# A three-layer perceiver block: cross-attention's token statistics, self-attention's weight loads and one transposed copy put in another order

## The chip, the cores and the metric

One core of one Trainium2 chip. The metric is the device time of one launch in microseconds; the median of several runs is compared. The core has a matrix engine (TensorE, PE), three engines for elementwise work (VectorE or DVE, ScalarE or ACT, GpSimd or POOL) and SyncE (SP), which here only issues DMA transfers. Each engine works through its own list of instructions in order; they wait for each other on semaphores.

## The reference

Three layers, each added to the residual stream x of 16 sequences of 64 tokens, 256 features. Cut to what the change touches:

```python
x = x + xattn(layernorm(x), ctx, ctx, ...)      # ctx: 16 x 256 rows of 256
x = x + attn(layernorm(x), W_qkv, b_qkv, W_out, b_out)
x = x + ffn(layernorm(x), ...)                  # 8 experts, each takes its top 256 tokens

def xattn(Q, K, V, ...):                        # 8 heads of 32
    q = (norm(Q, pre_g, pre_b) @ Wq); k = (norm(K, pre_g, pre_b) @ Wk); v = V @ Wv
    A = softmax(clip(q k^T / 16))
    O = norm(A v, ln_g, ln_b)
    return O + gelu(O @ Wo)
```

`norm` is a layer norm with scale and shift. All is float32.

## The kernel before

The 1024 tokens are eight pairs of sequences, 128 rows each, one partition per token. Cross-attention is a pipeline of eight steps, one per pair (`xattn_step`), after an opening (`xattn_first`); `schedule` writes steps 0 and 1 and steps 6 and 7 out in full and lets a loop run steps 2 to 5. Self-attention and the experts follow with the same scheme. There is no scheduler: every engine has its own program, written by hand in the order in which it runs, and step n of an engine does work of pair n, of pair n+1 (`proj`: projections for the next step), of pair n-1 (`post`: its output) and of pair n+2 (`ahead`: statistics and loads). In steps 0 to 5 `ahead` is true, in step 6 `proj` and `post` are, in step 7 only `post`.

What one step does, by engine:

- TensorE: the first scores of pair n (L456), the transposed queries of n+1 (`zq_transpose`, L413), its value projection (`keys_values`, L393 to L395), the second scores, then transposes of the probabilities (L467) with the key projection of n+1 (L421 to L423) between them, the query projection (`query_project`, L433), the output projection of n-1 (L446) and at last the values of pair n (L479). The query projection also waits for `onT_set`, because it writes the PSUM bank in which the transposed output of n-1 lies until VectorE has copied it out (`evac_onT`, L845).
- VectorE: clips and row maxima of the scores (`row_max`, L839 and L841), scaling of the keys of n+1 by their reciprocal deviations (`scale_k`, L809), `evac_onT`, `evac_q` (L830: it spreads the queries over the heads into bdq, which the next scores read), then `query(n+2)` (L802: zq, the tokens of a pair normalized) and `ctx_stats(n+2)` (L792 to L797), then the norm of the output of pair n (L911 to L917).
- ScalarE: `ctx_high(n+2)` (L1221: the context rounded to the fast matmul type, from the loaded ctxT), evacuation of zq, exponentials (L1188), evacuations of values, probabilities and keys.
- GpSimd: the output norm of n-1, `ctx_low(n+2)` (L1422: what the rounding left over), `key_rstd(n+2)` (L1418).
- SyncE: `load_pair` (512 KB of context in either layout) and `spread_rstd` (a pair's reciprocal deviations to DRAM and back, so that they lie along a row). `load_pair(m)` waits for `ctx_stats` and `ctx_low` of pair m-2, whose buffers it fills, and is queued behind the spread of pair m-2.

To normalize tokens, `query_stats` (L850 to L857, VectorE) takes the mean and variance, and `query_rstd` (L1444 to L1449, GpSimd) makes the scale of the double layer norm from the variance, in six operations of which each waits for the one before. Pairs 0 and 1 have this done in the opening, pairs 2 to 7 in step 0. In the opening GpSimd also makes constants for the later stages, behind `ctx_low(1)`.

In step 6, which has no pair n+2 to prepare, VectorE begins self-attention: `residual(m)` (L924 to L929) adds a pair's cross-attention output to x and takes its statistics, GpSimd answers with a_rstd (L1540), `z_attn(m)` (L933) normalizes. GpSimd takes up a_rstd there only behind a wait for all of self-attention's weights, since it adds the bias bo at the same time. These weights are seven transfers (sw 768 KB, swo 256 KB, bv and bo 128 KB each, b1 32 KB, wg 8 KB, bqk 2 KB; 1.3 MB in all).

Of the kernel before, what the change touches and what calls it, by code (L numbers as in the profile page):

```python
# [41 lines left out]
def build(nc, t, h_dram, out):  # L42
    ctx = ExitStack()
    with ctx:
# [240 lines left out]
        def _(sp):  # L285
# [38 lines left out]
            load_pair(1, 1)  # L324
            sp.dma_start(x[:, 2:PAIRS, :], x_pairs[:, 2:PAIRS, :]).then_inc(x_in, 16)
            spread_rstd(0, 0)
            with sp.Fori(0, 3) as i:
                load_pair(2 * i + 2, 0)
                spread_rstd(2 * i + 1, 1)
                load_pair(2 * i + 3, 1)  # L330
                spread_rstd(2 * i + 2, 0)
            spread_rstd(PAIRS - 1, 1)
            sp.dma_start(sw[:, :, :, :], t["sw"].rearrange("w (c p) n -> p w c n", p=P)).then_inc(sw_in, 16)
            sp.dma_start(swo[:, :, :], t["swo"].rearrange("(c p) n -> p c n", p=P)).then_inc(sw_in, 16)
            sp.dma_start(wg[:, :, :], t["wg"].rearrange("(c p) n -> p c n", p=P)).then_inc(sw_in, 16)
# [1 line left out]
            for w, n in ((bv, "bv"), (bo, "bo")):  # L337
                sp.dma_start(w[:, :], t[n].rearrange("(a n) -> a n", a=1).to_broadcast([P, D])).then_inc(sw_in, 16)
            sp.dma_start(b1[:, :, :], t["b1"]).then_inc(b1_in, 16)

            def load_expert(e, u):

# [431 lines left out]
        def _(dve):  # L774
# [68 lines left out]
            def evac_onT(n):  # L843
                dve.wait_ge(onT_mm, n + 1 + 1)
                v.tensor_copy(onT[:, :, :], X[:, D:2 * D].rearrange("p (c n) -> p c n", c=DK)).then_inc(onT_set, 1)  # L845
# [13 lines left out]
            def xattn_first():  # L859
                dve.wait_ge(wvh_set, 1)  # L860
                v.tensor_tensor(wv_l[:, :, :], wv[:, :, :], wv_h[:, :, :].bitcast(FP32), ALU.subtract).then_inc(wvl_set, 1)
                ctx_stats(0, 0, 1)
                dve.wait_ge(ch_set, 1)
                v.tensor_tensor(ctxT_l[0][:, :, :], ctxT[0][:, :, :], ctxT_h[0][:, :, :].bitcast(FP32),
                                ALU.subtract).then_inc(cl_set, 1)
                dve.wait_ge(x0_in, 16)
                query_stats(0, 2, 0)
                dve.wait_ge(wk_in, WK_ALL)
                key_weights()
                dve.wait_ge(x_rr_set, 1)  # L870
                query(0)
                ctx_stats(1, 1, 1)
                query(1)
                scale_k(0, 0, 1, 0)
                scale_k(0, 0, 1, 1)
                dve.wait_ge(const_set, 4)
                evac_q(0)

            def xattn_step(n, u, load, proj, post, ahead, second):
# [4 lines left out]
                if proj:  # L884
                    scale_k(n + 1, 1 - u, load, 0)
                    scale_k(n + 1, 1 - u, load, 1)
                if not post:
                    dve.wait_ge(x_in, 16)
                    query_stats(2, PAIRS, 3)
                if proj and not ahead:  # L890

                    residual(0)
                    z_attn(0)
                    residual(1)
                if post:
                    evac_onT(n - 1)
                if proj:
                    evac_q(n + 1)
                    if not post:
                        dve.wait_ge(x_rr_set, 2)  # L900
                    if ahead:
                        query(n + 2)
                        ctx_stats(n + 2, u, load + 1 - u)
                else:
                    dve.wait_ge(sw_in, SW_ALL)
                    dve.wait_ge(aconst_set, ACONST)
                    block_keys(0)
                    attn_evac_v(0, 0)
                    z_attn(1)
# [496 lines left out]
        def _(pool):  # L1406
# [44 lines left out]
            def xattn_first():  # L1451
# [12 lines left out]
                link(last, const_set, 4)  # L1464
                pool.wait_ge(w_in, W_ALL)
                key_rstd(1, 1)
                ctx_low(1, 1)


# [39 lines left out]
            def xattn_step(n, u, load, proj, post, ahead, second):  # L1509
                if post:  # L1510
                    rstd_out(n - 1)
                else:
                    query_rstd(2, PAIRS, 1)
                if post:
                    norm_out(n - 1)
                if ahead:
                    ctx_low(n + 2, u)
# [142 lines left out]
```

## Time and profile before

| | before |
|---|---|
| median of 3 runs | 385.99 us (384.97 to 393.09) |
| the profiled execution's own time | 388.75 us |
| its span | 386.6 us |
| TensorE busy | 322.6 us (83%) |
| VectorE busy | 273.1 us (71%) |
| ScalarE busy | 221.3 us (57%) |
| GpSimd busy | 174.9 us (45%) |

The page's timeline of TensorE's busy share is 9 or more tenths in most of its 40 slices of 9.7 us, but 4 at about 40 us and 4 at about 130 us, and 2 to 3 in the token search ahead of the experts at about 250 us. A time in a row of the timeline is that from the start of the span. What stands in brackets at the end of a row is how long the engine stood idle ahead of it and what released it. Matmuls are pipelined and their ends are modelled.

### The profile page before, as it was taken

The numbers are of one execution on the slowest core, as the hardware profiler recorded it, in microseconds if no ns is written. First come the engines' busy times: TensorE is split into PE (matmuls) and PEld (weight loads), VectorE is DVE, ScalarE is ACT, GpSimd is POOL, SyncE is SP. The second block draws the span as 40 slices with busy tenths as digits, with TensorE's granted clock in tenths as the row PEclk, the third lists the DMA queues.
The fourth block names the chain that finished last, engine by engine and source line by source line (L and its number), as shares of the span: only waits on it lengthen the run. The fifth ranks groups of instructions, "written<-read, shape, count | busy, mean of one in ns | idle before, by whom it ended". The sixth has DMA issues, their size and how long they took to land.

```text
span 386.6 us, 8441 instructions
## 1 busy us (share of the span) xinstructions
PE 322.6 (83%) x2858; PEld 270.7 (70%) x2867; DVE 273.1 (71%) x740; ACT 221.3 (57%) x435; POOL 174.9 (45%) x202
## 2 busy tenths in 40 slices
PE   7789499999999498899999993203799999999992
PEld 2678488888788376566666652102599999999992
DVE  3647678777787747979989774896647877786640
ACT  3168075685778508656454445500088888888861
POOL 1365754264264124634444411650537566756433
PEclk9599789999999879999999998555689999999997
DMA  7752051451410500950000001000345679667322
GB/s 238 241 158 99 2 136 11 129 136 7 131 27 12 158 2 0 272 193 29 29 28 27 27 29 54 2 0 1 130 171 148 171 255 274 169 172 244 40 29 27
DMA packets 27310, 38.74 MB, mean 100 GB/s; under 512 B 3728, under 2 KB 20624, under 8 KB 27280
## 3 DMA queue, kind: packets, MB, share of 16 engines
q1 hardware_dynamic: 24208, 34.15, 29.1%
q0 software_dynamic: 3072, 4.20, 5.7%
q8 instruction: 18, 0.29, 0.3%
q14 instruction: 12, 0.10, 0.1%
HBM read 34.12 MB, written 4.21 MB: 99 GB/s over the span
## 4 chain that ended last, share of the span: by engine, by line
PE 55%; DVE 17%; DMA 9%; issue 7%; ACT 5%; POOL 4%; SPq 1%; POOLq 1%; DVEq 0%; ACTq 0%
DMA shared<-rstd_dram 4%; PE bank L746 4%; PE bank L731 4%; PE bank L733 4%; PE bank L732 4%; PE bank L747 4%; PE bank L748 4%; PE bank L574 4%; PE bank L557 3%; DVE over L1048 3%; PE bank L433 2%; PE bank L456 2%; PE bank L623 2%; PE bank L597 2%; PE bank L479 2%
## 5 line engine op out<-in xcount | busy, mean ns | idle before, releaser
L1594 POOL DMA_INDIRECT out<-y,tok_out x16 | 29.6, 1849 | 41.1 <-ACT y L1369 39.0
L1117 DVE TENSOR_TENSOR hid_l<-bank,hid_h 128x512 fp32r<-128x512 f32 x32 | 22.1, 692 | 28.1 <-ACT bank L1391 28.1
L731 PE MATMUL bank<-exT_h,w_h 128*128 128x256 f32 x128 | 38.1, 297 | 0.4 <-DVE exT_l L1110 0.4
L1390 ACT ACTIVATE hid_h<-bank,b 128x256 fp32r<-128x256 f32 x64 | 32.4, 506 | 9.6 <-PE bank L733 9.6
L746 PE MATMUL bank<-w_h,hid_h 128*128 128x256 f32 x128 | 37.5, 293 | 0.3 <-DVE hid_l L1117 0.3
L732 PE MATMUL bank<-exT_l,w_h 128*128 128x256 f32 x128 | 37.4, 292 | 0.0
L733 PE MATMUL bank<-exT_h,w_l 128*128 128x256 f32 x128 | 37.4, 292 | 0.0
L747 PE MATMUL bank<-w_l,hid_h 128*128 128x256 f32 x128 | 36.1, 282 | 0.0
L748 PE MATMUL bank<-w_h,hid_l 128*128 128x256 f32 x128 | 36.1, 282 | 0.0
L1188 ACT ACTIVATE arena<-arena,nmx 128x256 f32<-128x256 f32 x64 | 29.1, 502 | 11.6 <-DVE nmx L841 11.4
L1532 POOL TENSOR_TENSOR arena<-skT,head_rows 128x512 f32<-128x512 f32 x16 | 20.1, 1278 | 34.5 <-ACT sqT L1282 34.5
L1391 ACT ACTIVATE bank<-bank,b 128x256 f32<-128x256 f32 x64 | 30.8, 481 | 0.0
L1418 POOL TENSOR_TENSOR c_rstd<-c_veps,minus_half 128x4 f32<-128x4 f32 x8 | 8.2, 1026 | 46.2 <-DVE c_veps L797 46.2
L839 DVE TENSOR_SCALAR arena<-bank 128x512 f32<-128x512 f32 x32 | 21.9, 685 | 7.9 <-PE bank L456 7.6
L731 PEld LDWEIGHTS bank<-exT_h,w_h 128*128 128x128 f32 x128 | 25.8, 202 | 0.4 <-DVE exT_l L1110 0.4
L732 PEld LDWEIGHTS bank<-exT_l,w_h 128*128 128x128 f32 x128 | 25.9, 202 | 0.0
L1583 POOL DMA_INDIRECT ex<-h_dram,tok x16 | 16.0, 999 | 21.7 <-issue 18.9
L733 PEld LDWEIGHTS bank<-exT_h,w_l 128*128 128x128 f32 x128 | 25.8, 201 | 0.0
L746 PEld LDWEIGHTS bank<-w_h,hid_h 128*128 128x128 f32 x128 | 24.4, 191 | 1.2 <-DVE hid_l L1117 1.1
L747 PEld LDWEIGHTS bank<-w_l,hid_h 128*128 128x128 f32 x128 | 24.5, 191 | 0.0
L748 PEld LDWEIGHTS bank<-w_h,hid_l 128*128 128x128 f32 x128 | 24.4, 191 | 0.0
L1601 POOL TENSOR_TENSOR w_l<-shared,w_h 128x512 fp32r<-128x512 f32 x18 | 23.3, 1352 | 0.1
(236 smaller groups left out, 978.4 us busy)
## 6 DMA issues: line engine op xcount, KB each, us to landing
shared<-in_w SPq DMA_DIRECT2D x16, 1024.0 KB, 8.6
shared<-in_ctx SPq DMA_DIRECT2D x8, 512.0 KB, 6.1
shared<-in_ctxT SPq DMA_DIRECT2D x8, 512.0 KB, 6.8
shared<-rstd_dram SPq DMA_DIRECT2D x8, 256.0 KB, 5.2
b<-in_b SPq DMA_DIRECT2D x8, 128.0 KB, 3.9
out<-x SPq DMA_DIRECT2D x8, 128.0 KB, 1.7
h_dram<-hh SPq DMA_DIRECT2D x8, 128.0 KB, 1.7
arena<-in_x SPq DMA_DIRECT2D x1, 768.0 KB, 9.1
```

The costliest lines, as they stand in the source:

```text
L731: mm(to, w1_h[u][:, c, cols], exT_h[:, c, :], start=(c == 0), stop=False)
L732: mm(to, w1_h[u][:, c, cols], exT_l[:, c, :], start=False, stop=False)
L733: last = mm(to, w1_l[u][:, c, cols], exT_h[:, c, :], start=False, stop=(c == DK - 1))
L746: mm(to, hid_h[:, f, cols], w2_h[u][:, f, :], start=(f == 0), stop=False)
L747: mm(to, hid_h[:, f, cols], w2_l[u][:, f, :], start=False, stop=False)
L748: last = mm(to, hid_l[:, f, cols], w2_h[u][:, f, :], start=False, stop=(f == FC - 1))
L1117: v.tensor_tensor(hid_l[:, fs, :], bank[k][:, :].rearrange("p (f n) -> p f n", f=2), hid_h[:, fs, :].bitcast(FP32), ALU.subtract).then_inc ...
L1188: last = a.activation(prob[:, h, :], prob[:, h, :], ACT.Exp, bias=nmx[:, h:h + 1])
L1390: a.activation(hid_h[:, f, :], features, ACT.Gelu, bias=bias)
L1391: last = a.activation(features, features, ACT.Gelu, bias=bias)
L1594: g.indirect_dma_start(out[:, :], bass.IndirectOffsetOnAxis(ap=tok_out[u][q][:, :], axis=0), y[u][q][:, :], None, compute_op=ALU.add).then ...
L1601: last = g.tensor_tensor(w1_l[u][:, :, cols], w1[u][:, :, cols], w1_h[u][:, :, cols].bitcast(FP32), ALU.subtract)
```

## The change

Three edits, none of which adds or drops an operation.

1. `query_stats` and `query_rstd` for pairs 2 to 7 move from step 0 into the opening: on VectorE ahead of the first `scale_k`, on GpSimd between `key_rstd(1)` and `ctx_low(1)`.
2. SyncE's loop over the pair loads is peeled by one round, and the seven transfers of self-attention's weights are issued between the rounds instead of behind them all.
3. In step 6 VectorE's order is `evac_onT(5)`, `residual(0)`, `evac_q(7)`, `z_attn(0)`, `residual(1)`; it was `residual(0)`, `z_attn(0)`, `residual(1)`, `evac_onT(5)`, `evac_q(7)`. In the other steps the order of what they do stays.

```diff
             spread_rstd(0, 0)
-            with sp.Fori(0, 3) as i:
-                load_pair(2 * i + 2, 0)
-                spread_rstd(2 * i + 1, 1)
-                load_pair(2 * i + 3, 1)
-                spread_rstd(2 * i + 2, 0)
-            spread_rstd(PAIRS - 1, 1)
+            load_pair(2, 0)
+            spread_rstd(1, 1)
+            load_pair(3, 1)
+            spread_rstd(2, 0)
             sp.dma_start(sw[:, :, :, :], t["sw"].rearrange("w (c p) n -> p w c n", p=P)).then_inc(sw_in, 16)
...
             sp.dma_start(b1[:, :, :], t["b1"]).then_inc(b1_in, 16)
+            with sp.Fori(1, 3) as i:
+                load_pair(2 * i + 2, 0)
+                spread_rstd(2 * i + 1, 1)
+                load_pair(2 * i + 3, 1)
+                spread_rstd(2 * i + 2, 0)
+            spread_rstd(PAIRS - 1, 1)
...
                 ctx_stats(1, 1, 1)
                 query(1)
+                dve.wait_ge(x_in, 16)
+                query_stats(2, PAIRS, 3)
                 scale_k(0, 0, 1, 0)
...
-                if not post:
-                    dve.wait_ge(x_in, 16)
-                    query_stats(2, PAIRS, 3)
+                if post:
+                    evac_onT(n - 1)
                 if proj and not ahead:
-
                     residual(0)
+                if proj:
+                    evac_q(n + 1)
+                if proj and not ahead:
                     z_attn(0)
                     residual(1)
-                if post:
-                    evac_onT(n - 1)
-                if proj:
-                    evac_q(n + 1)
+                if proj:
                     if not post:
                         dve.wait_ge(x_rr_set, 2)
...
                 key_rstd(1, 1)
+                query_rstd(2, PAIRS, 1)
                 ctx_low(1, 1)
...
-                else:
-                    query_rstd(2, PAIRS, 1)
-                if post:
                     norm_out(n - 1)
```

GpSimd in the opening: c_rstd is key_rstd(1), x_r and x_rr are the chain of query_rstd, ctxT_l is ctx_low, head_rows and what follows are constants. Before:

```order
L1463 MEMSET head_scale 32x1 x4
L1418 TENSOR_TENSOR c_rstd<-c_veps,minus_half 128x4
L1422 TENSOR_TENSOR ctxT_l<-shared,ctxT_h 128x1024
L1471 MEMSET head_rows 128x512
L1476 AFFINE_SELECT head_rows<-head_rows 128x512 x2
L1471 MEMSET causal 128x512
```

and now:

```order
L1422 TENSOR_TENSOR c_rstd<-c_veps,minus_half 128x4
L1448 TENSOR_TENSOR x_r<-x_v,minus_half 128x6
L1449 TENSOR_TENSOR x_rr<-x_r 128x6
L1450 TENSOR_TENSOR x_r<-x_rr,x_mv 128x6
L1451 TENSOR_SCALAR x_rr<-x_r 128x6
L1452 TENSOR_TENSOR x_r<-x_rr,minus_half 128x6
L1453 TENSOR_TENSOR x_rr<-x_r 128x6
L1426 TENSOR_TENSOR ctxT_l<-shared,ctxT_h 128x1024
L1476 MEMSET head_rows 128x512
```

The six operations of pairs 2 to 7, which stood behind all the constants, now stand ahead of ctxT_l of pair 1.

VectorE at the end of step 6, behind the last row maximum: shared is scale_k, the arena rows with a_stats, a_mv, a_negmean and a_veps are residual, z is z_attn, onT is evac_onT, bdq is evac_q. Before:

```order
L809 TENSOR_TENSOR shared<-bank,shared 128x512 x2
L924 TENSOR_TENSOR arena<-arena 128x256
L926 BN_STATS a_stats<-arena 128x6
L927 BN_AGGR a_mv<-a_stats 128x2
L928 TENSOR_SCALAR a_negmean<-a_mv 128x1
L929 TENSOR_SCALAR a_veps<-a_mv 128x1
L933 TENSOR_SCALAR z<-arena,a_negmean,a_rstd 128x256
...
L845 COPY onT<-bank 128x256
L830 TENSOR_SCALAR bdq<-bank,head_scale 128x4x64 x2
L911 RECIPROCAL rsum<-bank 128x8
```

and now:

```order
L813 TENSOR_TENSOR shared<-bank,shared 128x512 x2
L849 COPY onT<-bank 128x256
L928 TENSOR_TENSOR arena<-arena 128x256
L930 BN_STATS a_stats<-arena 128x6
L931 BN_AGGR a_mv<-a_stats 128x2
L932 TENSOR_SCALAR a_negmean<-a_mv 128x1
L933 TENSOR_SCALAR a_veps<-a_mv 128x1
L834 TENSOR_SCALAR bdq<-bank,head_scale 128x4x64 x2
L937 TENSOR_SCALAR z<-arena,a_negmean,a_rstd 128x256
```

The copy went from behind both residuals to the front, and bdq ahead of z and the second residual; the norm of the output (rsum) still follows all of them.

SyncE between the loads of pairs 3 and 4, now (b is b1; the rows without a transfer are left out):

```order
L297 DMA shared<-in_ctx 128x1024
L300 DMA shared<-in_ctxT 128x2x512
L307 DMA rstd_dram<-c_rstd 128x4
L311 DMA shared<-rstd_dram 128x512
L331 DMA sw<-in_sw 128x6x256
L332 DMA swo<-in_swo 128x2x256
L333 DMA wg<-in_wg 128x2x8
L334 DMA bqk<-in_bqk 128x4
L336 DMA bv<-in_bv 128x256
L336 DMA bo<-in_bo 128x256
L337 DMA b<-in_b 128x64
```

Before, the loads of pair 4 followed the spread at L311 directly, and the seven transfers came behind the spread of pair 7.

## Rows read from the trace of the kernel before

**Rows 1.** Timeline, TensorE: start us, length us, engine line operation [idle before]
```profile
25.98 1.14 PE L456 MATMUL bank<-shared,bdq 64*128 64x256 f32 x8 [1.13 <-DVE bdq L830]
...
27.23 0.36 PE L393 MATMUL bank<-wv_h,ctxT_h 128*128 128x256 f32 x1
...
36.94 2.06 PE L479 MATMUL bank<-v,arena 128*64 128x33 f32 x64
39.63 1.14 PE L456 MATMUL bank<-shared,bdq 64*128 64x256 f32 x8 [0.64 <-issue]
45.32 0.69 PE L413 MATMUL bank<-ident,zq 128*128 128x128 f32 x2 [4.55 <-DVE zq L802]
...
61.28 1.14 PE L456 MATMUL bank<-shared,bdq 64*128 64x256 f32 x8
...
119.82 1.13 PE L456 MATMUL bank<-shared,bdq 64*128 64x256 f32 x8
...
135.66 2.05 PE L433 MATMUL bank<-zqT,wq 128*128 128x128 f32 x8 [5.50 <-DVE onT L845]
...
141.62 1.14 PE L456 MATMUL bank<-shared,bdq 64*128 64x256 f32 x8
```

**Rows 2.** Timeline, VectorE, the opening to step 1
```profile
22.60 0.69 DVE L809 TENSOR_TENSOR shared<-bank,shared 128x512 f32<-128x512 f32 x1 [0.99 <-PE bank L423]
...
35.89 2.04 DVE L850 BATCH_NORM_STATS2 x_stats<-arena 128x6 f32<-128x256 f32 x6
...
38.66 0.87 DVE L830 TENSOR_SCALAR bdq<-bank,head_scale 128x256 f32<-128x256 f32 x2
...
59.65 1.40 DVE L792 BATCH_NORM_STATS2 c_stats<-shared 128x6 f32<-128x256 f32 x4
```

**Rows 3.** Timeline, GpSimd, the opening and step 0
```profile
23.28 2.36 POOL L1422 TENSOR_TENSOR ctxT_l<-shared,ctxT_h 128x1024 fp32r<-128x1024 f32 x1 [3.11 <-ACT ctxT_h L1221]
...
38.84 1.35 POOL L1444 TENSOR_TENSOR x_r<-x_v,minus_half 128x6 f32<-128x6 f32 x1 [3.48 <-DVE x_v L857]
...
42.77 2.34 POOL L1422 TENSOR_TENSOR ctxT_l<-shared,ctxT_h 128x1024 fp32r<-128x1024 f32 x1
```

**Rows 4.** Busy by windows: PE, PEld, DVE, ACT, POOL, granted clock, DMA, GB/s
```profile
24.00:26.00 2.00, 0.87 (x10) 0.71 (x8) 1.56 (x3) 1.38 (x3) 2.00 (x2) 1.00 0.00 0
...
46.00:48.00 2.00, 2.00 (x12) 2.00 (x11) 1.74 (x10) 0.81 (x2) 0.61 (x1) 0.50 0.00 0
```

**Rows 5.** Timeline, VectorE, end of step 6
```profile
129.10 0.69 DVE L809 TENSOR_TENSOR shared<-bank,shared 128x512 f32<-128x512 f32 x1 [0.37 <-PE bank L423]
...
132.89 0.80 DVE L933 TENSOR_SCALAR z<-arena,a_negmean,a_rstd 128x256 f32<-128x256 f32 x1 [1.61 <-POOL a_rstd L1540]
...
135.10 0.41 DVE L845 COPY onT<-bank 128x256 f32<-128x256 f32 x1
```

**Rows 6.** Timeline, GpSimd, step 6
```profile
132.30 0.55 POOL L1540 TENSOR_TENSOR a_rstd<-a_veps,minus_half 128x1 f32<-128x1 f32 x1 [6.53 <-DMA bo<-in_bo]
```

**Rows 7.** Timeline, SyncE: the issues of transfers
```profile
7.95 0.46 SPq L325 DMA_DIRECT2D arena<-in_x  x1
...
51.70 0.38 SPq L300 DMA_DIRECT2D shared<-in_ctxT  x1
...
123.50 1.30 SPq L333 DMA_DIRECT2D sw<-in_sw  x1
...
128.34 0.34 SPq L339 DMA_DIRECT2D b<-in_b  x1
```

**Rows 8.** DMA issues: count, KB each, median us from issue to landing
```profile
shared<-in_ctxT SPq DMA_DIRECT2D x8, 512.0 KB, 6.8
...
arena<-in_x SPq DMA_DIRECT2D x1, 768.0 KB, 9.1
```

**Rows 9.** Timeline, ScalarE, step 2
```profile
59.67 1.05 ACT L1221 CAST ctxT_h<-shared 128x1024 fp32r<-128x1024 f32 x1
...
64.83 0.91 ACT L1188 ACTIVATE arena<-arena,nmx 128x256 f32<-128x256 f32 x2 [1.20 <-DVE nmx L841]
```

## The prediction

> **What bounds the kernel now.** I read the timeline of TensorE first, since the page has it busy for 83% of the span, and looked for places where it stands still; then the timelines of VectorE, GpSimd and ScalarE at those places for who is late; then SyncE's issues and the transfers' times to landing. Inside cross-attention the work is a chain of eight steps, one per batch pair. I call the start of step n's first scores S_n. S_2 is at 61.28 and S_6 at 119.82 [rows 1]: four steps of 14.64 us each, with TensorE almost closed. Two steps are longer.
>
> Step 1 runs from 39.63 to 61.28, 21.65 us, so 7.0 more than a step of the loop [rows 1]. TensorE waits 4.55 us for the normalized queries of pair 2 (zq) before it can transpose them [rows 1]. VectorE takes the statistics of pairs 2 to 7 only at the end of step 0 (x_stats at 35.89), and GpSimd's chain of six small operations behind them runs from 38.84 to 42.77 [rows 2, 3]. The other 21.65 - 14.64 - 4.55 = 2.5 us are matmuls at half the clock: from 46 to 48 the granted clock is 0.50, the 1.2 GHz level [rows 4]. TensorE waits a further 0.64 us just ahead of S_1 for bdq, which stands behind the statistics on VectorE.
>
> Step 6 runs from 119.82 to 141.62, 21.8 us, 7.16 over a loop step [rows 1]. TensorE waits 5.50 us for onT, the copy of the transposed output. On VectorE that copy (135.10) is queued behind residual(0), z (132.89, itself 1.61 late) and residual(1) [rows 5]; z waits for GpSimd's a_rstd, and a_rstd waits for the last of self-attention's weights, bo [rows 6]. The remaining 1.7 us are again a lower clock after the wait.
>
> **The change, part by part.** No instruction is added or removed on any engine; everything is order.
>
> *Statistics ahead of the first scores, VectorE.* They need x, issued at 7.95 and 9.1 us in flight, there at 17.05 [rows 7, 8]. VectorE is free at 22.60 - 0.99 = 21.6 and would only wait for the key projection; from x_stats to the next instruction is 38.66 - 35.89 = 2.77 us [rows 2]. So scale_k starts at 24.4 rather than 22.60. Two scalings of 0.69 and bdq of 0.87 follow: bdq is whole at 26.6, and S_0 moves from 25.98 to about 26.6 [rows 1, 2]. Cost 0.6.
>
> *The same, GpSimd.* The six operations now stand between key_rstd(1) and ctx_low(1), and the queue is in order. ctx_low(1) ran from 23.28, as soon as ScalarE had ctxT_h; the value projection of pair 1, which reads it, began at 27.23 without a wait [rows 1, 3]. Now the chain starts when the statistics are there, 24.3, and takes 42.77 - 38.84 = 3.9 us [rows 3]; ctx_low follows at 28.2, takes 2.36 and ends at 30.6. TensorE would have wanted it at 27.23 + 0.6 = 27.8. It waits until 30.7, that is 2.9 us, and everything behind moves by 3.5 us. This is the price of the edit which its text does not show. Next late on GpSimd are the constants of the later stages, from 25.6 to 35.4 (38.84 less its idle 3.48), now 30.6 to 40.3, and then ctx_low(2) until 42.7 [rows 3]; TensorE wants that at S_1 + 1.25 = 43.7, so it is covered by 1.0 us.
>
> *What it gives.* Step 0's last values matmuls ended at 39.63 - 0.64 = 39.0 [rows 1]; plus 3.5 that is 42.5, and S_1 follows directly, as bdq(1) now waits only for its projection, which ends as the values begin (36.94, now 40.4). The zq wait of 4.55 and the half clock after it are gone. Step 1 is not quite a loop step: in the loop VectorE starts c_stats 1.63 us ahead of the scores (59.65 against 61.28) [rows 1, 2], here bdq (0.87) and zq (0.4) come first and leave about 0.75 us of lead. The row maxima behind it, and the scores that wait for them, are up to 0.9 late, against small waits of TensorE that absorb some. I take 0.6. S_2 = 42.5 + 14.64 + 0.6 = 57.7: a gain of 3.5 us.
>
> *The clock in step 0.* TensorE now has a wait of 1.13 + 0.6 = 1.7 us, then about 1.3 us of work, then the 2.9 us wait. After 1.13 us alone the clock stayed at 1.00; after 4.55 it was at 0.50 [rows 1, 4]. So the bounds are nothing and what the two earlier falls cost, 1.7 and 2.5 us; the pattern is nearer to the long waits, and I take their mean, 2.1. The Trainium skill (TensorE: Matmul & The Clock Gate, "Why this matters for your kernels") says that an idle gap between bursts of matmuls puts the engine back on the lower clock. By that rule the stall costs the 2.1 on top of its own length, by the 24 to 26 us row it costs nothing more.
>
> *Weights sooner.* SP issues the seven transfers from 123.50 to 128.7, 5.2 us of its time [rows 7]. They now stand behind pair 2's rstd spread and ahead of the loads of pair 4. With the rest of the timeline 3.5 us sooner, pair 4's ctxT is issued at 51.70 - 3.5 + 5.2 = 53.4 and with 6.8 us of flight is there at 60.2 [rows 7, 8]. ScalarE takes it at 59.67, now 56.2: it waits 4 us, and behind this cast stand the zq evacuation and the exponentials of step 2. These started at 64.83 after an idle 1.20; now the cast (1.05) ends at 61.25, the evacuation (0.8) at 62.1, and the exponentials would have wanted to start at 61.3 [rows 9]. They come 0.7 late, into a ScalarE with small gaps left. Between nothing and 0.7: I take 0.2. The other pairs' loads keep their places. If a clock loss shifts step 0, both sides move alike.
>
> *Step 6.* The weights are long there. VectorE's scalings end at 129.10 + 0.69 = 129.8, then comes onT; from the start of that copy to the query projection it was 135.66 - 135.10 = 0.56, so TensorE goes on at 130.35 and never cools [rows 1, 5]. residual(0) ended at 132.89 - 1.61 = 131.28, so it takes 1.5, and hides under the projection; bdq is whole at 132.6 with a_rstd (0.55) done meanwhile; z(0) and residual(1), which took 135.10 - 132.89 = 2.2 together, end at 134.8, about when pair 6's values do [rows 5, 6]. S_7 = 119.82 + 14.64 = 134.5 instead of 141.62: 7.2 us [rows 1]. Nothing after this changes order, so it is handed through to the end.
>
> **Sum.** 3.5 - 0.2 + 7.2 - 2.1 = 8.4 us. The profiled execution took 388.75 (span 386.6 and 2.15 around it): 380.35. It lies 0.7% above the median of the runs shown, 385.99; the same ratio (0.978) on the median gives 377.6.
>
> **The rivals.** (1) The same, but the clock holds through step 0: 2.1 us less, 375.5. For it speaks that TensorE works between the two waits; against it the length of the second. (2) GpSimd's new order costs nothing, because its chain is faster beside idle engines or the low part is not what the keys wait for last: the start then gains 2.9 and the clock's 2.1 more, 372.6. Against it: six operations that wait for each other took 3.9 with VectorE mostly idle. (3) A new wait takes part of the gain: pair 4's load holds ScalarE longer, or the norm work put behind bdq in step 6 reaches past the values (it has no room, each microsecond counts whole). With 2 to 4 us lost this way, 380 to 381.5. (4) Slower than before: pair 4's ctxT, behind seven transfers of 1.3 MB in one queue, lands so late that ScalarE stops step 2. From about 59.5 on each microsecond counts whole, so it decides when it lands after 68, over 14.5 us after its issue; 770 KB behind the opening loads took 9.1 [rows 8]. At 20 us in flight the time would be 392. (5) The change does nothing measurable, as when another wait of the same length was hidden under both stalls: 386. Nothing in TensorE's neighbours at either place speaks for it.
>
> **How the numbers follow.** Forecast 0.47 (its own range 376 to 379.5), rival 1 0.22, rival 2 0.05, rival 3 0.20, rival 4 0.03, rival 5 0.03. A measurement of this kernel tells about 2% from no change, and 2% faster is 378.3. Below it lie rivals 1 and 2 and some two thirds of the forecast, 0.58; slower by 2% 0.02; the rest, 0.40, within 2%. The range 374 to 381 leaves out rival 2, the far end of 3, and 4 and 5.
>
> **What would show it.** Right: on TensorE, a wait of 2 to 3 us ahead of pair 1's value projection, released by GpSimd's ctxT_l; no wait for zq; S_1 near 42.5 (or 44.6 with a slow stretch from 31 on), S_2 3.5 (1.4) sooner; a wait of ScalarE of about 4 us for ctxT in step 2; no wait above 0.6 us for onT in step 6, S_6 to S_7 under 15 us. Wrong: S_1 below 41, which says GpSimd's order is free; a step 2 above 16 us, which says pair 4's load is not; a step 6 above 16 us, a new wait behind bdq; or a slow clock anywhere after S_2 that was not there before.

## The result, and the profile of the changed kernel

| | before | after |
|---|---|---|
| median | 385.96 us (384.97 to 393.09) | 376.49 us (375.84 to 377.86) |
| ratio, 95% interval | | 0.9715 [0.9661, 0.9769] |
| the profiled execution | 388.75, span 386.6 | 377.86, span 375.7 |

The change is 9.5 us faster by the medians, 10.9 by the spans of the two profiled executions. The quotient of the two medians would be 0.9755; the ratio in the table compares fast executions alone, and the same kernel measured 0.9743 and 0.9725 later (r1_after_again, r11_after_5), so the change is worth 2.5 to 2.9%. TensorE's timeline of after, in the columns of [rows 1]:

```profile
26.92 1.13 PE L460 MATMUL bank<-shared,bdq 64*128 64x256 f32 x8 [1.64 <-ACT shared L1203]
...
31.16 0.39 PE L397 MATMUL bank<-wv_h,ctxT_h 128*128 128x256 f32 x1 [2.73 <-POOL ctxT_l L1426]
...
35.72 1.14 PE L460 MATMUL bank<-shared,bdq 64*128 64x256 f32 x8
...
44.36 1.13 PE L460 MATMUL bank<-shared,bdq 64*128 64x256 f32 x8
...
65.28 0.65 PE L471 MATMUL bank<-ident,arena 128*128 128x128 f32 x4 [0.46 <-ACT arena L1192]
...
128.34 1.13 PE L437 MATMUL bank<-zqT,wq 128*128 128x128 f32 x8
132.25 1.14 PE L460 MATMUL bank<-shared,bdq 64*128 64x256 f32 x8
```

The first and second scores of a step both stand as L460; those at 26.92, 44.36 and 132.25 are S_0, S_1 and S_7. S_2 is at 59.39 and S_6 at 117.88. The 4.55 us wait for zq and the 5.50 us wait for onT of [rows 1] are gone, and a new wait of 2.73 us for ctxT_l stands ahead of pair 1's value projection. Against before, S_2 is 1.89 us sooner (61.28 to 59.39), S_6 1.94, S_7 9.37. Self-attention starts at 145.45 instead of 154.78 and the experts' first matmul at 267.87 instead of 277.26, so 9.4 us are carried through. The last 1.5 us of the difference of the spans arise there: that burst of matmuls begins at the 1.2 GHz level in both kernels, some 2.8 us long in after and 6 us in before. This length was between 1 and 3.8 us in the other runs below, those on the kernel before included, so I count it as no part of the change. How much of it the medians hold isn't shown.

GpSimd's timeline of after, the opening and step 0, against [rows 3]:

```profile
24.88 1.32 POOL L1448 TENSOR_TENSOR x_r<-x_v,minus_half 128x6 f32<-128x6 f32 x1 [4.72 <-DVE x_v L861]
...
28.77 2.35 POOL L1426 TENSOR_TENSOR ctxT_l<-shared,ctxT_h 128x1024 fp32r<-128x1024 f32 x1
31.05 0.52 POOL L1476 MEMSET head_rows<- 128x512 f32 x1
...
40.50 0.30 POOL L1510 IOTA info<- 128x64 bf16 x1
40.70 2.36 POOL L1426 TENSOR_TENSOR ctxT_l<-shared,ctxT_h 128x1024 fp32r<-128x1024 f32 x1
```

The chain of the statistics stands ahead of ctx_low(1), the constants take 31.05 to 40.8, and ctx_low(2) follows. VectorE's timeline of after, the statistics in the opening, the end of step 0, step 1 and the end of step 6, against [rows 2, 5]:

```profile
21.92 2.05 DVE L854 BATCH_NORM_STATS2 x_stats<-arena 128x6 f32<-128x256 f32 x6
...
24.55 0.17 DVE L860 TENSOR_SCALAR x_negmean<-x_mv 128x6 f32<-128x6 f32 x1
...
43.27 0.40 DVE L806 TENSOR_SCALAR zq<-arena,x_negmean,x_rr 128x256 f32<-128x256 f32 x1
43.60 1.40 DVE L796 BATCH_NORM_STATS2 c_stats<-shared 128x6 f32<-128x256 f32 x4
...
53.71 1.29 DVE L813 TENSOR_TENSOR shared<-bank,shared 128x512 f32<-128x512 f32 x2 [0.51 <-DMA shared<-rstd_dram]
...
127.78 0.42 DVE L849 COPY onT<-bank 128x256 f32<-128x256 f32 x1
...
130.41 0.81 DVE L937 TENSOR_SCALAR z<-arena,a_negmean,a_rstd 128x256 f32<-128x256 f32 x1
```

The onT copy now stands ahead of z, and z has no wait ahead of it. ScalarE's timeline of after in step 2, against [rows 9]:

```profile
62.60 1.05 ACT L1225 CAST ctxT_h<-shared 128x1024 fp32r<-128x1024 f32 x1 [4.72 <-DMA shared<-in_ctxT]
...
64.25 0.89 ACT L1192 ACTIVATE arena<-arena,nmx 128x256 f32<-128x256 f32 x2
```

The cast waits 4.72 us for pair 4's ctxT. The busy shares of after by windows, step 0, in the columns of [rows 4] (the granted clock is the third number from the end):

```profile
28.00:30.00 2.00, 0.43 (x4) 0.19 (x2) 1.91 (x3) 1.30 (x4) 1.92 (x3) 1.00 0.71 271
30.00:32.00 2.00, 0.84 (x6) 0.84 (x7) 0.76 (x2) 0.41 (x2) 1.92 (x3) 0.94 0.05 14
32.00:34.00 2.00, 2.00 (x11) 2.00 (x11) 0.00 (x0) 0.35 (x1) 1.73 (x4) 0.50 0.77 258
34.00:36.00 2.00, 2.00 (x13) 1.87 (x13) 0.00 (x0) 1.22 (x4) 1.62 (x5) 0.71 0.01 4
```

The clock holds through the 2.73 us wait and falls only after the work has begun again, to the 1.2 GHz level from about 31.8 to 35.2.

### The profile page after: what moved, and what is told of

It is laid out like the page before. It is cut to its first block, busy times and chain, and to the rows that moved or that the text cites. A ratio compares the mean times of both kernels' runs of the same rounds, so it can differ in the third digit from the quotient of the medians.

```text
span 375.7 us, 8421 instructions
## 1 busy us (share of the span) xinstructions
PE 317.5 (85%) x2858; PEld 266.8 (71%) x2867; DVE 270.5 (72%) x740; ACT 220.4 (59%) x435; POOL 174.7 (47%) x202
## 4 chain that ended last, share of the span: by engine, by line
PE 63%; DVE 14%; DMA 6%; ACT 5%; issue 4%; POOL 3%; SPq 2%; POOLq 1%; DVEq 0%; ACTq 0%
PE bank L750 4%; PE bank L735 4%; PE bank L751 4%; PE bank L752 4%; PE bank L578 4%; PE bank L737 4%; PE bank L736 4%; DMA shared<-in_ctxT 3%; PE bank L561 3%; PE bank L471 3%; DVE over L1052 3%; PE bank L483 3%; PE bank L460 3%; PE bank L437 2%; PE bank L397 2%
## 5 line engine op out<-in xcount | busy, mean ns | idle before, releaser
L1596 POOL DMA_INDIRECT out<-y,tok_out x16 | 29.6, 1850 | 39.6 <-ACT y L1373 37.5
L1534 POOL TENSOR_TENSOR arena<-skT,head_rows 128x512 f32<-128x512 f32 x16 | 20.1, 1275 | 34.5 <-ACT sqT L1286 34.5
```

The costliest lines, as they stand in the source:

```text
L1596: g.indirect_dma_start(out[:, :], bass.IndirectOffsetOnAxis(ap=tok_out[u][q][:, :], axis=0), y[u][q][:, :], None, compute_op=ALU.add).then ...
```

## The experiments

In each, S_n is the start of step n's first scores, as in the prediction. All are set against a kernel before on the same chip.

### The changed kernel again, and GpSimd's order

The changed kernel, unedited (r1_after_again):

> The changed kernel once more, unedited, beside the three that follow. My theory: of the 10.9 us between the two profiled spans, 1.9 come from the opening and steps 0 and 1, 7.4 from step 6, and 1.6 from the experts' first matmuls, which ran 2.8 us at the lower clock in the changed kernel's profile against 6.1 in that of before; this last part is no work of the change and may come out anywhere between 0 and 2 us from run to run, while the start of self-attention (the first score matmul of it) should stand within 0.3 us of 145.45. Rival: the change itself shortens the slow stretch of the experts; then it is short here too, near 2.8 us.

377.57 us, ratio 0.9743 [0.9692, 0.9794], span 374.2. S_0 25.37, S_1 42.82, S_2 58.32, S_7 130.88: step 0 took 17.45 (after: 17.44), with the wait for ctxT_l at 2.74. The steps repeat within some tenths; S_0 moves by more than a microsecond from run to run (25.37 and 26.92).

The low part of pair 1's keys ahead of the statistics' chain (r2_low_first):

```diff
                 key_rstd(1, 1)
-                query_rstd(2, PAIRS, 1)
                 ctx_low(1, 1)
+                query_rstd(2, PAIRS, 1)
```

> The changed kernel with one line moved: on GpSimd in the opening, ctx_low(1) goes back ahead of query_rstd for pairs 2 to 7. My theory, that GpSimd's queue makes the wait of 2.7 us ahead of pair 1's value projection: the wait is gone, the clock stays up in step 0, S_1 comes at 26.9 + 13.0 = 39.9 instead of 44.36; the constants and then ctx_low(2) end near 42.1, so TensorE waits up to 1 us for that after S_1, and S_2 is near 55.8 instead of 59.39, 3.6 us sooner, about 373 in all. Rival: pair 1's value projection is late anyway, by its load or by ScalarE; then S_1 stays above 43 and nothing is gained.

377.34 us, 0.9732 [0.9686, 0.9779]: the same time, although the wait is gone, the clock stays up and step 0 takes 12.94 us instead of 17.45, 4.5 less. S_0 is 2.2 us later than in the unedited run, at 27.62, and step 1 takes 17.34 instead of 15.50, so S_2 is at 57.90, only 0.4 sooner. Of these 2.2 us 0.9 were there before the moved line could act, as the statistics (x_stats) begin at 21.28 here and at 20.37 in the unedited run. For the other 1.3, and for step 1, VectorE's timeline of this run says why:

```profile
21.28 2.05 DVE L854 BATCH_NORM_STATS2 x_stats<-arena 128x6 f32<-128x256 f32 x6
...
23.91 1.51 DVE L860 TENSOR_SCALAR x_negmean<-x_mv 128x6 f32<-128x6 f32 x1
...
39.48 2.16 DVE L806 TENSOR_SCALAR zq<-arena,x_negmean,x_rr 128x256 f32<-128x256 f32 x1
41.55 1.39 DVE L796 BATCH_NORM_STATS2 c_stats<-shared 128x6 f32<-128x256 f32 x4
```

GpSimd's timeline at the same times:

```profile
23.04 2.36 POOL L1426 TENSOR_TENSOR ctxT_l<-shared,ctxT_h 128x1024 fp32r<-128x1024 f32 x1 [2.23 <-ACT ctxT_h L1225]
...
39.13 2.36 POOL L1426 TENSOR_TENSOR ctxT_l<-shared,ctxT_h 128x1024 fp32r<-128x1024 f32 x1
```

And TensorE's second scores of step 1:

```profile
47.26 1.14 PE L460 MATMUL bank<-shared,bdq 64*128 64x256 f32 x8 [2.26 <-DVE arena L843]
```

Both of VectorE's long operations end with GpSimd's ctx_low: 25.42 against 25.40, and 41.64 against 41.49. In after the same two took 0.17 and 0.40 us. Behind the first stand the scalings and S_0, behind the second the statistics of pair 2 and the row maxima, for which TensorE waits 2.26 us. The Trainium skill (SBUF — State Buffer, "Who interferes with whom") says that VectorE's `tensor_scalar` between operands in SBUF can take a pair of ports that it shares with GpSimd, and that the later of the two then waits for the whole of the other's instruction. These rows agree to 0.15 us. From the start of the statistics to S_0 it is 6.34 us here and 5.00 in after, and to S_2 36.62 against 37.47 in after and 37.95 in the unedited run.

Matmuls whose result nothing uses, put into the two waits of step 0 so that the clock stays up (r3_keep_clock):

```diff
+                keep_clock(7)
...
                     zq_transpose(n + 1)
+                    if not post:
+                        keep_clock(12 if n == 0 else 0)
                     keys_values(n + 1, w, 0)
```

> The changed kernel with idle matmuls in its two waits of step 0: 7 after the first query projection and 12 after the transposes of pair 1, each 512 columns, into a bank that nothing reads then. It changes the clock alone: the wait for GpSimd stays. My theory: the value projection of pair 1 starts near 31.2 as before but runs at the upper clock, so S_1 comes 1.7 to 2 us sooner, near 42.5, and S_2 near 57.6. Rival, that the clock fell for another reason or that the idle matmuls delay the real ones: S_1 at 44.4 or later.

377.19 us, 0.9736 [0.968, 0.9792]. The clock stays at 1.00 and step 0 takes 15.98 us, 1.5 less; step 1 takes 16.50, 1.0 more than in the unedited run on this chip and 1.5 more than in after. From S_0 to S_2 it is 32.48 us, in after 32.47. In the unedited run on this chip S_0 to S_2 is 32.95. With the clock kept, zq takes 1.42 us beside ctx_low(2) (39.32 to 41.68), 1.0 more than alone, as VectorE's timeline shows:

```profile
40.41 1.42 DVE L809 TENSOR_SCALAR zq<-arena,x_negmean,x_rr 128x256 f32<-128x256 f32 x1
```

And TensorE waits 1.60 us for the row maxima:

```profile
47.46 1.13 PE L460 MATMUL bank<-shared,bdq 64*128 64x256 f32 x8 [1.60 <-DVE arena L846]
```

So the slow clock of step 0, which costs 1.5 us there, costs between nothing and 0.5 at S_2. By r2_low_first GpSimd's order costs 4.5 us of step 0 by its wait and the slow clock, but without it S_2 is only 0.9 to 1.3 us sooner, counted from the statistics: 1.3 us go back at S_0 and 1.8 in step 1. Without the wait or the slow clock the end of step 0 runs into ctx_low(2), which stands at the same place in GpSimd's list, behind 9.7 us of constants.

The weights one place earlier in SyncE's queue, ahead of pair 2's rstd spread (r4_weights_gap):

```diff
             load_pair(3, 1)
-            spread_rstd(2, 0)
             sp.dma_start(sw[:, :, :, :], t["sw"].rearrange("w (c p) n -> p w c n", p=P)).then_inc(sw_in, 16)
...
             sp.dma_start(b1[:, :, :], t["b1"]).then_inc(b1_in, 16)
+            spread_rstd(2, 0)
```

> The changed kernel with the seven weight transfers issued one place sooner, between the loads and the spread: after load_pair(3) and ahead of spread_rstd(2), where SyncE has nothing to issue from 31.6 to 46.9. My theory: ScalarE's wait of 4.72 us for pair 4's ctxT is gone, and with it the 0.46 us that TensorE waits for probabilities in step 2; step 2 goes from 14.92 to 14.4 or 14.6, the total 0.3 to 0.5 us less, which only the trace can tell. Rival: the transfers meet pair 3's load and make ScalarE or the spread of pair 2 late, and S_2 comes after 59.6.

377.81 us, 0.975 [0.9703, 0.9797]. ScalarE has no wait for pair 4's ctxT; the exponentials of step 2 start behind the usual idle 1.21, and step 2 takes 14.48 us (after 14.92, unedited on the same chip 14.73). S_2 to S_6 is 57.84 against 58.49 and 58.19. But with the weights where the change puts them, step 2 took 14.39 us in r3_keep_clock and 14.41 in r11_after_5, behind waits of ScalarE of 4.19 and 4.22 us. So in the trace the weights' place costs something between nothing and 0.5 us, too little for the measured time.

### Each edit alone

Edit 1 alone, on the kernel before (r5_stats_only):

```diff
                 query(1)
+                dve.wait_ge(x_in, 16)
+                query_stats(2, PAIRS, 3)
                 scale_k(0, 0, 1, 0)
...
                 key_rstd(1, 1)
+                query_rstd(2, PAIRS, 1)
                 ctx_low(1, 1)
...
```

> The kernel before with the first edit alone: the statistics and GpSimd's chain of pairs 2 to 7 in the opening. My theory: the wait for zq is gone and the wait for ctx_low(1) is there; S_2 near 59.3 instead of 61.28, a gain of 1.9 us in all, 0.5% and too small for the times to tell; step 6 stays 21.8 us long. Rival: the opening costs as much as step 1 gives, S_2 at 61 or later.

386.66 us, 0.9969 [0.9932, 1.0007]: nothing that can be told from no change. In the trace S_2 is 2.9 us sooner than before (58.39) and S_6 3.2 (116.66), but step 6, which I had expected to keep its length, takes 23.75 us, 2 more than before. GpSimd's row shows on what it waits:

```profile
130.83 0.55 POOL L1537 TENSOR_TENSOR a_rstd<-a_veps,minus_half 128x1 f32<-128x1 f32 x1 [8.22 <-DMA bo<-in_bo]
```

bo was issued at 124.05, 3.4 us sooner than before (127.47), but from there to a_rstd it was 6.8 us instead of 4.8. With edit 3 alone it was 6.7, from 126.99 to 133.72, and with edits 1 and 3 (r8_no_weights) 6.3, from 125.13 to 131.40.

Edit 2 alone, on the kernel before (r6_weights_only):

```diff
-            with sp.Fori(0, 3) as i:
...
+            load_pair(2, 0)
+            spread_rstd(1, 1)
+            load_pair(3, 1)
+            spread_rstd(2, 0)
             sp.dma_start(sw[:, :, :, :], t["sw"].rearrange("w (c p) n -> p w c n", p=P)).then_inc(sw_in, 16)
...
+            with sp.Fori(1, 3) as i:
```

> The kernel before with the second edit alone: the weights issued between the rounds of pair loads. My theory: z in step 6 no longer waits 1.6 us for a_rstd, so the copy of onT starts that much sooner, at about 133.4, and TensorE's wait of 5.5 us shrinks to 3.8; the clock still falls; ScalarE waits about 4 us for pair 4 and step 2 grows by 0.3 to 0.5. Together 1.3 to 2 us less. Rival: the weights' lateness is what makes the stall, and the wait for onT goes below 2 us, a gain above 4.

386.58 us, 1.0 [0.9954, 1.0046], which neither shows nor excludes the 1.3 to 2 us expected. In the trace step 6 takes 20.31 us, 1.5 less than before: z doesn't wait any more, but the onT copy still stands behind z, and TensorE waits 4.63 us for it instead of 5.50:

```profile
133.26 2.04 PE L437 MATMUL bank<-zqT,wq 128*128 128x128 f32 x8 [4.63 <-DVE onT L849]
```

Edit 3 alone, on the kernel before (r7_copy_only):

```diff
+                if post:
+                    evac_onT(n - 1)
                 if proj and not ahead:
                     residual(0)
+                if proj:
+                    evac_q(n + 1)
...
                     z_attn(0)
```

> The kernel before with the third edit alone: in step 6 onT and bdq ahead of z and the second residual, the weights as late as they were. My theory: this edit alone brings nearly all of step 6's gain. onT is copied right behind the scalings, TensorE has no wait and keeps its clock; z still waits for a_rstd until about 132.9 and the second residual ends near 135.2, so the norm of pair 6 and the row maxima of step 7 come some 0.8 us late: step 6 is 14.4, step 7 grows by up to 0.8, the total 6.6 to 7.4 us less. Rival: without the weights the wait only moves behind bdq and costs 2 us or more.

380.72 us, 0.983 [0.9746, 0.9914]. Step 6 takes 14.84 us; but the second scores of step 7 now wait, and self-attention starts 5.43 us sooner than before, not 7. VectorE's timeline there:

```profile
134.31 0.80 DVE L934 TENSOR_SCALAR z<-arena,a_negmean,a_rstd 128x256 f32<-128x256 f32 x1 [1.75 <-POOL a_rstd L1541]
```

And TensorE's, steps 6 and 7:

```profile
130.44 1.13 PE L433 MATMUL bank<-zqT,wq 128*128 128x128 f32 x8 [0.58 <-DVE onT L845]
...
140.20 1.13 PE L456 MATMUL bank<-shared,bdq 64*128 64x256 f32 x8 [1.77 <-DVE arena L839]
```

z waits 1.75 us for a_rstd, which waits for bo. The norm of pair 6 and the row maxima stand behind z, and TensorE waits 1.77 us for these.

The changed kernel without edit 2, that is with SyncE's loop and the weights behind it as before (r8_no_weights):

```diff
-            load_pair(2, 0)
-            spread_rstd(1, 1)
-            load_pair(3, 1)
-            spread_rstd(2, 0)
+            with sp.Fori(0, 3) as i:
...
```

> The changed kernel without its second edit: the weights go back behind all pair loads, the statistics and the copy stay as changed. My theory: ScalarE does not wait for pair 4 and step 2 is 14.6 instead of 14.92; step 7 grows by up to 0.8 by z's wait. The two nearly cancel: within 0.7 us of the changed kernel. Rival: the weights are needed, and this one is 2 us or more slower than the changed kernel.

379.83 us, 0.9822 [0.9732, 0.9911], 2.3 to 3.3 us above the three medians of the changed kernel; I had expected 0.7 at most. Step 6 takes 14.57 us, then the same wait comes at the second scores of step 7:

```profile
137.87 1.13 PE L456 MATMUL bank<-shared,bdq 64*128 64x256 f32 x8 [1.57 <-DVE arena L839]
```

Self-attention starts at 147.02, 1.57 later than in after. So edit 2, for which alone the times show nothing, is worth 1.6 us in the trace once the onT copy is out of the way, through the second scores of step 7 and not through step 6.

### What stands ahead of S_2

Both low parts ahead of the constants, pair 1's ahead of the statistics' chain too (r9_both_lows):

```diff
                 key_rstd(1, 1)
-                query_rstd(2, PAIRS, 1)
                 ctx_low(1, 1)
+                query_rstd(2, PAIRS, 1)
+                ctx_low(2, 0)
...
                 if ahead:
-                    ctx_low(n + 2, u)
+                    if post:
+                        ctx_low(n + 2, u)
```

> After's kernel with GpSimd's order in the opening changed twice: the low part of pair 1's keys (ctx_low(1)) ahead of the chain of the queries' rstd, and the low part of pair 2's (ctx_low(2)) right behind that chain, ahead of the constants of the later stages. My theory: S_2 was held by ctx_low(2), which in the two kernels without the wait in step 0 ran at 39 to 41.7, beside VectorE's copy of zq(2); that copy took 2.16 and 1.42 us instead of 0.40, and the row maxima and the rstd spread behind it came late, so step 1 took 17.3 and 16.5 us instead of 15.0. With ctx_low(2) done by about 32, zq(2) takes 0.4 again, no TensorE wait above 0.8 ahead of the second scores of step 1, step 0 stays near 13 (S_1 about 40.5), step 1 is 15.0 to 15.5, S_2 is 55.5 to 56, and the whole is 2 to 3 us under the after kernel: ratio to it 0.992 to 0.995. Rival: step 1 is bound by something fixed, the spread of the rstd through DRAM behind the loads in SyncE's queue; then S_2 stays at 57.9 to 58.3 with ctx_low(2) gone from there, VectorE's scalings wait for the spread by 2 us or more, and the time is after's. Second rival: ctx_low(2) at 29.5 to 32 holds VectorE's copies of step 0 instead; then S_1 comes 1 to 2 us later than 40.5 and half of the gain is lost.

375.91 us, 0.9679 [0.9637, 0.972]. zq, now beside small IOTA operations, takes 0.71 us. S_1 is at 41.57 and S_2 at 57.38, a little sooner than in any run above with edit 1, but 1.4 us later than the latest that I expected. The first scores of step 0 ran at the 1.2 GHz level behind a wait of 2.96 us, and step 0 took 14.46 us, 1.5 more than in the next run. TensorE's row:

```profile
27.11 2.08 PE L460 MATMUL bank<-shared,bdq 64*128 64x256 f32 x8 [2.96 <-ACT shared L1203]
```

The same, with the weights ahead of pair 2's spread as well, by the diff of r4_weights_gap (r10_both_lows_gap):

> The same as the run with both low parts early, and in SyncE's queue self-attention's weights one place earlier: ahead of pair 2's rstd spread, where the queue waits anyway. My theory: on top of that run step 2 loses its wait for pair 4's ctxT (ScalarE waited 4.72 us for it in the after kernel, step 2 took 14.92; 14.48 with the weights in the gap), so S_3 comes 0.3 to 0.5 us sooner again; the best version, 3 us under the after kernel. Rival: with S_1 and the statistics of pair 2 three us sooner the queue has no gap left, the weights' issues (5 us) push pair 2's rstd spread back, VectorE's scaling of pair 2 waits for it by 1 to 3 us, and S_2 comes that much later than in the other run, which would then be the better one.

376.54 us, 0.9699 [0.9656, 0.9741], span 372.9. Behind a wait of 3.02 us the clock stayed up this time:

```profile
27.50 1.13 PE L460 MATMUL bank<-shared,bdq 64*128 64x256 f32 x8 [3.02 <-ACT shared L1203]
```

Step 0 took 12.96, step 1 15.18, step 2 14.37, S_2 at 55.64. zq took 0.43 us. SyncE issued the weights between 27.6 and 32.1, in idle time. From S_0 to S_2 it is 28.14 us, in the run above 30.27: with ctx_low(2) out of the way nothing covers a slow clock in step 0, though the two also differ in the weights' place.

The changed kernel on the same chip (r11_after_5):

> The after kernel once more, as the measure for the two runs with the low parts early, on the same chip: 376 to 378 us, ratio to before 0.970 to 0.978; step 0 above 17 us with the wait for ctxT_l of 2.5 to 3 us and slow clock behind it, step 1 about 15.0 to 15.5, step 6 14.4.

376.68 us, 0.9725 [0.9681, 0.9769], span 374.3; S_0 25.76, step 0 17.19, S_2 58.53. So S_2 moved by 2.9 us in the trace of the run above, of which 2.4 are left at the experts' start and 1.4 at the end of the span, while the medians of these three lie within 0.8 us: the times don't show the 3 us that I expected.

As r10_both_lows_gap, with ctx_low(1) held back until the statistics are done (r12_lows_behind_stats):

```diff
                 key_rstd(1, 1)
+                pool.wait_ge(x_step, 6)
                 ctx_low(1, 1)
```

> The run with both low parts early and the weights in SyncE's gap, with one wait more: GpSimd starts the low part of pair 1's keys (ctx_low(1)) only when VectorE has the last operation of the statistics (x_v). My theory: VectorE's small operation x_negmean took 0.17 us in the after kernel and 1.46 to 1.51 in the three runs where ctx_low(1) ran beside it, and S_0 was 1.4 us later for that; VectorE's scalings that read a bank of PSUM are not held, since in the kernel before one took its usual 0.69 us at 23.99 beside ctx_low (23.28 to 25.64). So x_negmean takes 0.17 again, S_0 is back at 25.5 to 26.5, ctx_low(1) starts at 23.5 to 24 and ends ahead of pair 1's value projection, which does not wait; steps 0, 1 and 2 stay at 13, 15.2 and 14.4 us; S_2 is about 54 and the whole 3.5 to 4.5 us under the after kernel, near 372 to 373. Rival: VectorE's scalings beside ctx_low are held after all (two of them in 1.27 us now take 2 to 3), and S_0 stays at 27 to 27.5. Second rival: S_0 varied by 0.8 us between runs of one kernel, and the 1.4 was mostly that; then S_0 doesn't come sooner although x_negmean is short.

375.02 us, 0.9659 [0.9622, 0.9696], span 373.1. x_negmean takes 0.17 us, the two scalings beside ctx_low (22.92 to 25.28) their usual 1.28, and S_0 is the earliest of all, 24.96. From the start of the statistics to S_0 it is 5.00 us again, as in after, where the two runs above have 6.28 and 6.34; the rest of the early S_0 is an opening that began early. VectorE's timeline:

```profile
22.59 0.17 DVE L860 TENSOR_SCALAR x_negmean<-x_mv 128x6 f32<-128x6 f32 x1
22.67 0.16 DVE L861 TENSOR_SCALAR x_v<-x_mv 128x6 f32<-128x6 f32 x1
22.75 1.28 DVE L813 TENSOR_TENSOR shared<-bank,shared 128x512 f32<-128x512 f32 x2
...
49.40 1.29 DVE L813 TENSOR_TENSOR shared<-bank,shared 128x512 f32<-128x512 f32 x2 [2.59 <-DMA shared<-rstd_dram]
```

These scalings read a bank of PSUM, and are not held. Step 0 took 12.95. But S_2 came at 55.08, not at the 54 I expected: step 1 took 17.17. VectorE waits 2.59 us for pair 2's rstd, because GpSimd takes up its part only behind the last constant. GpSimd's timeline:

```profile
31.43 0.53 POOL L1478 MEMSET head_rows<- 128x512 f32 x1
...
40.92 0.30 POOL L1512 IOTA info<- 128x64 bf16 x1
41.12 1.02 POOL L1422 TENSOR_TENSOR c_rstd<-c_veps,minus_half 128x4 f32<-128x4 f32 x1
```

VectorE had delivered c_veps at 39.4. The starts of the statistics in the opening (x_stats), of key_rstd(2) (c_rstd on GpSimd) and of the steps:

| run | x_stats | S_0 | S_1 | c_rstd(2) | S_2 | c_rstd to S_2 | x_stats to S_2 |
|---|---|---|---|---|---|---|---|
| after | 21.92 | 26.92 | 44.36 | 45.81 | 59.39 | 13.6 | 37.5 |
| pair 1's low part first | 21.28 | 27.62 | 40.56 | 43.76 | 57.90 | 14.1 | 36.6 |
| clock kept | 20.53 | 25.52 | 41.50 | 43.96 | 58.00 | 14.0 | 37.5 |
| both low parts | 20.83 | 27.11 | 41.57 | 43.32 | 57.38 | 14.1 | 36.6 |
| both, weights in the gap | 21.16 | 27.50 | 40.46 | 41.93 | 55.64 | 13.7 | 34.5 |
| the same, behind statistics | 19.96 | 24.96 | 37.91 | 41.12 | 55.08 | 14.0 | 35.1 |

S_1 varies by 6.5 us, c_rstd to S_2 by 0.6; in the kernel before it is 13.9. The start of the opening varies by 2 us between runs, which no edit of these makes. Counted from the statistics, the last run reaches S_2 0.6 us later than the one above it: GpSimd's constants held c_rstd back by 1.7 us there (39.4 to 41.12). The way from there is the write of the reciprocal deviations to DRAM and their return (in the last run 49.40 - 42.14 = 7.3 us), the scalings, the onT copy, the query projection and the values. That the constants, put behind key_rstd(2), would free the rest was not tried.

## Why the prediction came out as it did

It gave 377.6 us for 376.49, and a ratio of 0.978 for 0.9715 [0.9661, 0.9769], a little above that interval. On the profiled execution, 388.75 - 380.35 = 8.4 us were predicted, and 9.4 us at the experts' start and 10.9 at the end were measured.

- **S_0 about 26.6.** 26.92, with the statistics from 21.92 (21.6 was forecast); in other runs of this order 25.4 to 26.8, with the start of the opening. Held.
- **GpSimd's order costs a wait of 2.9 us at pair 1's value projection.** 2.73; the chain ran 24.88 to 28.8, ctx_low to 31.1. Held, and r2_low_first shows that it is the order: without it the wait is gone.
- **The clock falls behind it, 2.1 us.** It fell, for 3.4 us, and step 0 without it took 1.5 us less (r3_keep_clock). S_1 at 44.36, for 44.6. That the fall costs 2.1 us at S_2 was the step's conclusion, and there it missed: with the clock kept, S_0 to S_2 was 32.48 us, for 32.47 in after and 32.95 in the unedited run on the same chip, so it costs 0.5 at most. Rival 1 (375.5 if the clock holds) has its test in r3_keep_clock, which gave 377.19. For rival 2 (372.6 if GpSimd's order is free) r2_low_first is the nearest that was run: step 0 loses the 4.5 us, and the whole is at 377.34, since S_0 and step 1 pay for most of it.
- **ctx_low(2) "covered by 1.0 us".** TensorE didn't wait for it, as said. But its cost lies elsewhere: it holds zq(2) on VectorE where the two meet. In after it ended at 43.06 and zq began at 43.27, so the stall of step 0 itself keeps them apart. In before they did meet. VectorE's row there, with ctx_low at 42.77 [rows 3]:

```profile
42.85 2.41 DVE L802 TENSOR_SCALAR zq<-arena,x_negmean,x_rr 128x256 f32<-128x256 f32 x1 [3.32 <-POOL x_rr L1449]
```

  2.0 of the 4.55 us of TensorE's wait for zq were this hold, not the chain to which I put all of it. The sum was not touched, since the whole wait went away.
- **Step 1 14.64 + 0.6.** 15.03; the second scores waited 0.58 us for the row maxima. S_2 was forecast 1.4 us sooner with the clock's loss, and was 1.9. Held.
- **Pair 4's load: ScalarE waits 4 us, TensorE 0.2.** 4.72 (4.2 to 4.7 in the other runs), and between nothing and 0.5 in step 2; TensorE's wait in after is the 0.46 at 65.28. Held within 0.3 us.
- **Step 6 gives 7.2 us.** 7.43: onT at 127.78, no wait, the clock at 1.00 through it. The second residual ended at 132.7, half a microsecond behind pair 6's values, about as said, and the norm behind it held nothing up. What I had not asked is what it would cost with z late: r7_copy_only and r8_no_weights put it at 1.8 and 1.6 us, in step 7: the norm of pair 6 and the next row maxima stand behind z. Edit 2 takes this away.
- **What was not in the sum.** 1.5 us at the experts' start, from a slow clock that was shorter in this execution. It lay in no edit, and varied as much between runs.
- **Rivals 3, 4 and 5** (a new wait takes 2 to 4 us, pair 4's ctxT after 68 us, no change) didn't come: ctxT was there at 62.6, and step 2 took 14.92 us.

So the time came out near the forecast, and the sum up to S_2 did so partly by luck. With the clock kept, S_0 to S_2 was forecast at 57.7 - 26.6 = 31.1 us and took 32.5, since the hold of zq by ctx_low(2) was not in the sum; the clock's fall was then charged with 2.1 us, and it costs 0.5 at most. The two errors nearly cancel: what step 0 loses by the clock is for the most part covered in step 1. Step 6's 7.2 us were right in their mechanism.

## What to carry to other kernels

A term that is worked out at one place (a stall, a slow clock) counts only as far as the next thing that doesn't move: here a long operation behind another engine's list of constants, which held the next step's statistics, took back 1.8 of the 4.5 us of GpSimd's order, and 1.0 to 1.5 of the 1.5 us of the clock. Before pricing a stall, look for what stands at a fixed time behind it, and follow one operation whose distance to the end is the same in all runs (here key_rstd(2), 13.6 to 14.1 us ahead of S_2). Edits that each do nothing alone can be worth their time together: edits 1 and 2 measured 0.997 and 1.0 alone, while all three give 0.9715 and edit 3 alone 0.983. The last two intervals overlap; it is the traces that show edit 1 giving 1.9 us at S_2 and edit 2 1.6 in step 7.

The version with both low parts early and behind the statistics is the fastest measured, 375.02 us and 0.9659 [0.9622, 0.9696]; against the changed kernel's 0.9715, 0.9743 and 0.9725 the intervals overlap, so its lead of 0.6 to 0.8% is likely and not settled. Nor is its lead over the version with the weights in the gap (0.9699 [0.9656, 0.9741]).

## What the runs showed of the hardware

- **VectorE held by GpSimd.** A `tensor_scalar` from SBUF to SBUF waits for the end of GpSimd's 128x1024 `tensor_tensor`, and its row shows this as its own length: zq 2.41, 2.16 and 1.42 us for 0.40, and x_negmean on 128x6 elements 1.51, 1.46 and 1.51 us for 0.17. VectorE's `tensor_tensor` from a bank of PSUM (0.69 us a piece in [rows 2]; 1.28 for two above) isn't held, nor is bdq (0.87 to 0.88), which reads one too. A row that is longer than its like is a wait, though the profile puts no bracket behind it.
- **The clock after the same wait.** Behind 2.96 us of idle TensorE at S_0 the clock fell to the 1.2 GHz level (both low parts early), behind 3.02 us twice not (pair 1's low part first, and both with the weights in the gap). In after it fell behind the shorter wait of 2.73 us, after some 0.7 us of new work. The length of a wait alone doesn't tell whether it falls.
- **A transfer's flight.** From the issue of bo, 128 KB, to the a_rstd that waits for it, it was 4.8, 6.8, 6.7 and 6.3 us in four kernels that issue it in the same order in the same queue (before, edit 1 alone, edit 3 alone, edits 1 and 3). With z and the onT copy behind it this goes with the 2 us by which step 6 differs (21.80 before, 23.75 with edit 1 alone). What sets it was not tried.
